# Output projection of batches 2 and 3 on float32 operands, and bv added to v

### What is the reference?

```python
h = x
for _ in range(3):
    a = adj @ h;  av = concat([a, a])
    z = sigmoid(av @ w3.T + w3_b + h @ u3.T + u3_b)
    r = sigmoid(av @ w4.T + w4_b + h @ u3.T + u3_b)
    h = (1 - z) * h + z * tanh(av @ w5.T + w5_b + (r * h) @ u5.T + u5_b)
x1 = layernorm(x + h)
q, k, v = x1 @ Wq + bq, x1 @ Wk + bk, x1 @ Wv + bv        # 8 heads of 32
attn = softmax(q @ k.T / sqrt(32) + (1 - adj) * -1e9)
out = layernorm(x1 + (attn @ v) @ Wo + bo)
```

### What does the change do?

For batches 2 and 3 the projection multiplies oT itself with the float32 Wo that the load left in its staging buffer: per half and block one float32 matmul in place of three fp32r ones, so `o` waits for oT's first half, `ol` for its second, and the steps `oT_hi` and `oT_lo` of these batches are gone. Their bias bv is added by VectorE to v as it leaves PSUM, from a copy of bv in 128 rows that a new load brings into wq's staging buffer. Batches 0 and 1 keep the old form. All engines' orders differ from before, those of the first steps too. FULL_SCORES is empty, and the step `k_lo` stands in no list of ScalarE, so their branches make no instructions.

```diff
@@ -24,6 +24,8 @@
 
 RING = 4
 COPIER = ("AVAVAVAA", "AVAVAVAA", "AVAVAVAV", "AVAVAVVV")
+FULL_PROJECTION = (2, 3)
+FULL_SCORES = ()
...
 TENSOR_ORDER = in_order("""
-    xt:0 warm:3 u:000 ul:000 xt:1 a:000 al:000 u:001 a:001 ul:001 al:001 r:000 rl:000 r:001 rl:001 z:000 z:001
-    v:000 a:100 u:100 w:000 wl:000 al:100 u:101 v:001 w:001 t:000 wl:001 ul:100 a:101 r:100 a:010 ul:101
...
-    ol:10 ol:11 q:30 k:30 vv:30 turn:20 turn:21 turn:22 score:30 turn:23 tri:20 turn:30 mix:20 turn:31
-    score:21 turn:32 turn:33 tri:30 mix:30 score:31 turn:24 turn:25 turn:26 turn:27 turn:34 tri:21
-    mix:21 turn:35 turn:36 o:20 turn:37 o:21 ol:20 ol:21 tri:31 mix:31 o:30 o:31 ol:30 ol:31
+    xt:0 warm:2 u:000 ul:000 xt:1 a:000 al:000 u:001 a:001 al:001 ul:001 r:000 rl:000 r:001 rl:001 z:000 a:100
+    al:100 u:100 z:001 v:000 ul:100 w:000 wl:000 r:100 rl:100 v:100 t:000 v:001 w:001 u:010 a:010 al:010
...
+    wl:121 k:20 q:20 t:121 turn:14 turn:15 turn:16 turn:17 vv:20 tri:11 mix:11 score:20 x1:30 o:10 o:11
+    ol:10 ol:11 q:30 k:30 vv:30 turn:20 turn:21 turn:22 score:30 tri:20 turn:23 mix:20 turn:30 turn:31
+    score:21 turn:32 turn:33 tri:30 mix:30 turn:24 score:31 turn:25 turn:26 turn:27 turn:34 tri:21
+    mix:21 turn:35 o:20 turn:36 ol:20 turn:37 ol:21 tri:31 mix:31 o:30 ol:30 ol:31
 """)
 SCALAR_ORDER = in_order("""
-    x_hi:000 xT_hi:000 hi:u3 hi:adjT x_hi:001 xT_hi:001 a_hi:000 hi:w4 a_hi:001 hi:w3 r_tanh:000
...
-    copy:20 copy:22 exp:30 exp2:30 spread:20 exp:31 exp2:31 exp:32 copy:30 exp2:32 exp:33 exp2:33
-    oT_hi:20 exp:24 copy:32 exp2:24 exp:25 spread:30 exp2:25 exp:26 exp2:26 exp:27 exp2:27 exp:34
-    copy:24 exp2:34 copy:26 exp:35 exp2:35 exp:36 exp2:36 spread:21 exp:37 exp2:37 oT_hi:21 copy:34
-    oT_hi:30 spread:31 oT_hi:31
+    x_hi:000 hi:u3 xT_hi:000 hi:adjT x_hi:001 xT_hi:001 a_hi:000 hi:w4 a_hi:001 hi:w3 r_tanh:000
...
+    spread:11 oT_hi:11 x1T_hi:30 exp:20 exp2:20 exp:21 exp2:21 q_hi:30 exp:22 k_hi:30 exp2:22 exp:23
+    exp2:23 copy:20 copy:22 spread:20 exp:30 exp2:30 exp:31 exp2:31 exp:32 exp2:32 exp:33 exp2:33
+    copy:30 exp:24 copy:32 exp2:24 spread:30 exp:25 exp2:25 exp:26 exp2:26 exp:27 exp2:27 exp:34 exp2:34
+    copy:24 copy:26 exp:35 exp2:35 spread:21 exp:36 exp2:36 exp:37 exp2:37 copy:34 spread:31
 """)
 VECTOR_ORDER = in_order("""
-    x_lo:000 make:power lo:u3 xT_lo:000 xT_full:000 lo:adjT x_lo:001 xT_lo:001 sum:w4 a_lo:000 lo:w4
...
-    copy:23 mask2:31 mask:32 mask2:32 moments2:10 mask:33 oT:20 stats2:11 mask2:33 copy:31 moments2:11
-    var2:10 mask:24 mask2:24 rcp:30 mask:25 copy:33 mask2:25 mask:26 var2:11 mask2:26 oT:30 mask:27
-    norm2:10 mask2:27 mask:34 mask2:34 mask:35 rcp:21 copy:25 mask2:35 copy:27 mask:36 oT_lo:20 mask2:36
-    mask:37 mask2:37 norm2:11 copy:35 oT:21 copy:36 rcp:31 oT_lo:21 copy:37 oT_lo:30 y2:20 y2:21 oT:31
-    stats2:20 stats2:21 oT_lo:31 moments2:20 moments2:21 var2:20 var2:21 y2:30 y2:31 stats2:30 stats2:31
-    moments2:30 norm2:20 var2:30 moments2:31 norm2:21 var2:31 norm2:30 norm2:31
+    xT_lo:000 x_lo:000 lo:u3 lo:adjT xT_full:000 x_lo:001 xT_lo:001 sum:w4 a_lo:000 lo:w4 sum:w3
...
+    mask:23 stats2:10 mask2:23 moments2:10 q_lo:30 y2:11 k_lo:30 v:30 var2:10 rcp:20 copy:21 stats2:11
+    mask:30 mask2:30 mask:31 copy:23 mask2:31 mask:32 mask2:32 mask:33 oT:20 mask2:33 moments2:11
+    copy:31 mask:24 rcp:30 mask2:24 mask:25 copy:33 mask2:25 mask:26 var2:11 mask2:26 oT:30 mask:27
+    mask2:27 mask:34 mask2:34 mask:35 rcp:21 copy:25 copy:27 mask2:35 mask:36 mask2:36 mask:37 norm2:10
+    oT:21 mask2:37 copy:35 norm2:11 copy:36 rcp:31 copy:37 y2:20 stats2:20 moments2:20 y2:21 var2:20
+    oT:31 stats2:21 moments2:21 norm2:20 y2:30 var2:21 stats2:30 y2:31 moments2:30 stats2:31 var2:30
+    moments2:31 norm2:21 var2:31 norm2:30 norm2:31
 """)
 POOL_ORDER = in_order("""
-    npow:020 npow:021 fan:00 x1_bo:00 fan:01 x1_bo:10 npow2:00 fan:10 npow2:01 npow:120 fan:11 npow:121
-    x1_bo:20 fan:20 fan:30 x1_bo:30 npow2:10 fan:21 npow2:11 fan:31 npow2:20 npow2:21 npow2:30 npow2:31
+    npow:020 npow:021 x1_bo:00 fan:00 fan:01 x1_bo:10 fan:10 npow2:00 npow:120 npow2:01 fan:11 npow:121
+    fan:20 fan:30 npow2:10 npow2:11 x1_bo:20 fan:21 fan:31 x1_bo:30 npow2:20 npow2:21 npow2:30 npow2:31
 """)
 DMA_ORDER = in_order("""
     load:x0.0 load:u3 load:adjT load:x0.1 load:w4 load:w3 load:bias load:w5 load:u5 load:x1 load:xT1
-    load:hold load:wk load:wq load:adj load:wv load:wo load:rows store:10 store:11 store:00 store:01
-    store:20 store:21 store:30 store:31
+    load:hold load:wk load:wq load:adj load:wv load:wo load:rows load:bv store:00 store:01 store:10
+    store:11 store:20 store:21 store:30 store:31
 """)
 
 
-def build(nc, x, xT, adj, adjT, w3T, u3T, w4T, w5T, u5T, wq, wk, wv, wo, bo, biases, out):
+def build(nc, x, xT, adj, adjT, w3T, u3T, w4T, w5T, u5T, wq, wk, wv, wo, bo, bv, biases, out):
     f32, f32r = mybir.dt.float32, mybir.dt.float32r
     ALU, ACT = mybir.AluOpType, mybir.ActivationFunctionType
     HC = HEADS * C
@@ -163,6 +164,7 @@
         bo_rows = sb("bo_rows", [P, D])
 
         bias_loaded, adj_loaded, bo_loaded = sem("bias_loaded"), sem("adj_loaded"), sem("bo_loaded")
+        bv_loaded = sem("bv_loaded")
         hi_ready, lo_ready, sum_ready = sem("hi_ready"), sem("lo_ready"), sem("sum_ready")
         w5_summed = sem("w5_summed")
         pair_summed, mask_step = sem("pair_summed"), sem("mask_step")
@@ -331,6 +333,8 @@
         room = [half(t, n) for t in (lanes[1].spare[1], *stage) for n in range(2)]
         staged |= dict(zip(("u3", "u5", "wq", "wk", "wv", "wo", "adjT"), room))
 
+        bv_rows, wo_full = staged["wq"][:, 0, :], staged["wo"]
+
         def half_of(name, n):
             return staged[name][:, n * C:(n + 1) * C, :].rearrange("p c n -> p (c n)")
 
@@ -351,6 +355,10 @@
                     sp.dma_start(mask[:], adj).then_inc(adj_loaded, 16)
                 elif what == "rows":
                     sp.dma_start(bo_rows[:], bo.partition_broadcast(P)).then_inc(bo_loaded, 16)
+                elif what == "bv":
+
+                    sp.wait_ge(lo_ready, order_of["wq"] + 1)
+                    sp.dma_start(bv_rows, bv.partition_broadcast(P)).then_inc(bv_loaded, 16)
                 elif what == "hold":
 
                     sp.wait_ge(lanes[0].h_new, C)
@@ -569,14 +577,17 @@
                             ours = L.copied_by(on, slot, range(h * HEADS_PER_CHUNK))
                             if ours:
                                 wait_copied(pe, L, slot, ours[-1])
+                    qT, kT, terms = L.qT[slot % PAIR], L.kT[slot % PAIR], TERMS
+                    if batch in FULL_SCORES:
+                        qT, kT, terms = [qT[0].bitcast(f32)], [kT[0].bitcast(f32)], TERMS[:1]
                     for n in range(C):
-                        for t, (l, r) in enumerate(TERMS):
+                        for t, (l, r) in enumerate(terms):
                             for k in range(h * HEADS_PER_CHUNK, (h + 1) * HEADS_PER_CHUNK):
                                 last = nc.tensor.matmul(
                                     L.score_bank[k % HEADS_PER_CHUNK][:, n * N:(n + 1) * N],
-                                    L.of_head(L.qT[slot % PAIR][l], k)[:, n * P:(n + 1) * P],
-                                    L.of_head(L.kT[slot % PAIR][r], k),
-                                    start=(t == 0), stop=(t == len(TERMS) - 1))
+                                    L.of_head(qT[l], k)[:, n * P:(n + 1) * P],
+                                    L.of_head(kT[r], k),
+                                    start=(t == 0), stop=(t == len(terms) - 1))
                     last.then_inc(L.scored, 1)
                 if name == "turn":
 
@@ -613,7 +624,15 @@
                                 L.v_sb[slot % PAIR][:, a, of * HEAD_DIM:(of + 1) * HEAD_DIM],
                                 L.probsT[of][:, a, :], start=(a == 0), stop=(a == C - 1))
                     last.then_inc(L.mixed, 1)
-                if name == "o":
+                if name == "o" and batch in FULL_PROJECTION:
+
+                    pe.wait_ge(L.oT_made, at(GROUPS, 0))
+                    wait_copied(pe, L, slot, HEADS - 2)
+                    wait_copied(pe, L, slot, HEADS - 1)
+                    for n in range(C):
+                        nc.tensor.matmul(L.out_bank[n][:, 0:D], L.oT[:, 0, n * P:(n + 1) * P], wo_full[:, 0, :],
+                                         start=True, stop=False, skip_group_check=True)
+                elif name == "o":
 
                     pe.wait_ge(L.oT_hi_made, at(GROUPS, h))
                     if h == 0:
@@ -625,7 +644,11 @@
                             nc.tensor.matmul(L.out_bank[n][:, 0:D], L.oT_parts[l][:, h, n * P:(n + 1) * P],
                                              w_s["wo"][r][:, h, :], start=(h == 0 and t == 0), stop=False,
                                              skip_group_check=True)
-                if name == "ol":
+                if name == "ol" and batch in FULL_PROJECTION:
```

(95 more changed lines are left out.)

### Where does the old version spend its time?

One profiled execution on the slowest core, in us unless ns is written; L12 is line 12 of the kernel. 1 busy time (PEld: TensorE's weight loads), 2 busy tenths in 40 slices (PEclk: granted clock), 3 DMA queues, 4 the chain that ended last, 5 costly groups with the idle time before them and its releaser, 6 DMA issues.

```text
span 184.9 us, 4249 instructions; the slowest of 8 cores (184.1 to 184.9 us)
## 1 busy us (share of the span) xinstructions
PE 172.6 (93%) x1608; PEld 161.5 (87%) x1608; DVE 141.8 (77%) x384; ACT 117.2 (63%) x312; POOL 16.8 (9%) x30
## 2 busy tenths in 40 slices
PE   6799999999999999999999999999999999788960
PEld 6699999999999999999999898999799879557740
DVE  0687768623576997987667787698898999899993
ACT  4447745374785436255719799398598449899810
POOL 1000000000000000110000304001020400042022
PEclk9999999999999999999999999999999999999997
DMA  4995000740000000000000000000000000000203
GB/s 126 225 309 196 0 0 0 165 152 5 0 0 4 0 0 0 4 0 4 0 0 4 0 2 5 0 4 0 0 4 2 0 4 0 0 5 28 87 4 113
DMA packets 4676, 6.70 MB, mean 36 GB/s; under 512 B 560, under 2 KB 3248, under 8 KB 4656
## 3 DMA queue, kind: packets, MB, share of 16 engines
q1 hardware_dynamic: 4656, 6.43, 12.0%
HBM read 5.38 MB, written 1.05 MB: 35 GB/s over the span
## 4 chain that ended last, share of the span: by engine, by line
PE 82%; ACT 6%; DMA 3%; DVE 3%; issue 2%; SPq 1%; POOL 0%; POOLq 0%; DVEq 0%; ACTq 0%
PE gate_bank L399 63%; PE gate_bank L586 6%; DMA x<-x 3%; PE gate_bank L575 3%; PE gate_bank L505 3%; PE gate_bank L611 3%; ACT r_tanh L737 3%; ACT z_tanh L737 2%; PE gate_bank L625 2%; DVE x L901 1%; PE gate_bank L523 1%; PE gate_bank L630 1%; PE gate_bank L595 1%; SPq L359 1%; ACT aT_parts L751 0%
## 5 line engine op out<-in xcount | busy, mean ns | idle before, releaser
L399 PE MATMUL gate_bank<-aT_parts,w_hi 128*128 128x256 f32 x288 | 49.3, 282 | 0.0
L399 PEld LDWEIGHTS gate_bank<-aT_parts,w_hi 128*128 128x128 f32 x288 | 40.2, 188 | 0.3
L399 PE MATMUL gate_bank<-aT_parts,w_lo 128*128 128x256 f32 x144 | 28.6, 280 | 0.0
L399 PEld LDWEIGHTS gate_bank<-aT_parts,w_lo 128*128 128x128 f32 x144 | 22.1, 189 | 0.0
L737 ACT ACTIVATE r_tanh<-r_tanh,stat 128x256 f32<-128x256 f32 x32 | 16.0, 503 | 6.5 <-DVE stat L943 6.5
L399 PE MATMUL gate_bank<-rhT_parts,u_hi 128*128 128x256 f32 x96 | 17.7, 286 | 0.0
L737 ACT ACTIVATE z_tanh<-z_tanh,stat 128x256 f32<-128x256 f32 x32 | 15.9, 502 | 0.0
L943 DVE CUSTOM_DVE_ANT_0 r_tanh<-gate_bank,mask 128x256 f32<-128x256 f32 x32 | 12.1, 418 | 2.9 <-PE gate_bank L575 2.8
L399 PEld LDWEIGHTS gate_bank<-rhT_parts,u_hi 128*128 128x128 f32 x96 | 13.7, 189 | 0.4 <-issue 0.4
L668 ACT ACTIVATE r_tanh<-gate_bank,bias_r 128x256 f32<-128x256 f32 x24 | 10.0, 471 | 6.1 <-PE gate_bank L399 6.1
L654 ACT ACTIVATE aT_parts<-gate_bank 128x512 fp32r<-128x512 f32 x12 | 7.1, 593 | 10.6 <-PE gate_bank L399 10.6
(11 more groups left out here) (147 smaller groups left out, 455.4 us busy)
## 6 DMA issues: line engine op xcount, KB each, us to landing
x<-x SPq DMA_DIRECT2D x4, 256.0 KB, 8.0
out<-x SPq DMA_DIRECT2D x8, 128.0 KB, 2.3
spare_a<-w4T SPq DMA_DIRECT2D x1, 512.0 KB, 7.7
spare_b<-w3T SPq DMA_DIRECT2D x1, 512.0 KB, 8.4
spare_a<-w5T SPq DMA_DIRECT2D x1, 512.0 KB, 10.3
hT<-xT SPq DMA_DIRECT2D x2, 256.0 KB, 9.6
spare_b<-u3T SPq DMA_DIRECT2D x1, 256.0 KB, 3.1
stage<-adjT SPq DMA_DIRECT2D x1, 256.0 KB, 5.1
```

The costliest lines, as they stand in the source:

```text
L399: last = nc.tensor.matmul(psum, left_at(left[l], c), right_at(right[r], c), start=(start and n == 0), stop=(stop and n == wanted[-1]), ski ...
```

### How fast was the old version?

| | |
|---|---|
| time, median of 3 | 187.09 us (186.95 to 187.15) |
| the profiled execution | 186.71 us, span 184.9 us |
| spans of the 8 cores | 184.1 to 184.9 us |
| mean granted TensorE clock of a core | 0.990 to 0.997 |

### What did the forecast say?

TensorE was taken as the limit from 20 to 140 us, a chain of waits across engines in the last 40 us; 0.37 + 0.7 - 0.3 gives 0.8 us, plus 0.2 us beside the chain: 187.1 to 186.1 us, range 185.0 to 187.2.

### Did it help?

| | before | after |
|---|---|---|
| time, median | 187.12 us (186.95 to 187.50) | 189.15 us (188.96 to 189.68) |
| the profiled execution | 186.71 us, span 184.9 us | 189.18 us, span 187.1 us |
| spans of the 8 cores | 184.1 to 184.9 us | 183.7 to 187.1 us |

The account below looks back on a forecast made before the run.

Parts of the forecast that it names:

- The first 20 us: Start of the kernel, before the 20 to 140 us where TensorE was called the limit; the prediction gave it no term.
- The way to the other side: First 140 us: late operands, 0.3 us each, plus 0.3 us in batches 2 and 3 each, give 187.8 us; slower, chance 0.12.
- The sum for the projection: Projections in the last 40 us: 0.37 + 0.7 - 0.3, so 0.8 us saved.
- work that goes beside the chain: VectorE and ScalarE, nearly full from 160 to 175 us, lose work off the chain: 0.2 us saved.
- Whole matmuls: Batch 2's projection on the chain: 4 whole matmuls, 1.72 us, replace 12 rounded parts, 1.40 us; TensorE pays 0.3 us more.
- The last additions earlier: End of the kernel: without rounding and parts, last additions begin at about 178.0 us, not 178.76 us; 0.7 us saved.
- ScalarE's rounding for batch 2: Batch 2's projection: one ScalarE piece on the chain goes away, 0.37 us saved.
- Adding bv at the price of the plain copy: VectorE, adding the bias bv: costs about what the plain copy did.

### Why was the prediction wrong?

**What set the time.** The forecast was 186.1 us, 185.0 to 187.2 us; the kernel took 189.15 us. It became 2.0 us slower because VectorE's list now makes the rests of xT and x (what an operand has beyond its rounded part) ahead of that of u3. Behind a few small matmuls, whose results nothing reads, TensorE does the first four u products, x turned with u3, and then sits idle for 0.7 to 1.2 us until the rest of u3 is there. On some of the cores its clock then stays at, or falls to, 1.2 GHz for several microseconds (0.213 in place of 0.117 us for 256 columns). On four of the five cores so hit it had not risen yet: they ran the four products ahead of the pause in 1.22 us, against 0.74 us at the upper level. Core 2 started the first product of aT (adj @ h, turned) at 17.00 us, against 13.66 us before, and the slowest core is the time; from there to its end it was 1.1 us quicker than before (170.1 against 171.2 us). Putting only the changed first steps of ScalarE and VectorE into the old kernel made it 1.98% slower (190.23 us); moving only VectorE's rest of u3 ahead again, with three small matmuls as in the old kernel, brought the changed kernel from a ratio of 1.0118 to 0.9991.

**The first 20 us, at nothing in the sum: the step that failed.** The prediction says that TensorE is the limit from 20 to 140 us and that the change only reorders its work there; the start, whose orders change too, has no term. A busy share of 119.97 of 120 us says that TensorE never waited in that stretch. It doesn't say how fast the matmuls ran, and it leaves out the first 20 us, where the number of matmul records on core 2 fell from 126 to 96 in about the same busy time (17.30 and 17.02 us), a loss of 3.3 us.

**The way to the other side, operands that come late a few times in the first 140 us, at 0.3 us each, for 187.8 us: right in kind, wrong in size.** One operand came late in the first 10 us, by 0.7 to 1.2 us. On the cores whose clock was up soon behind it that cost about 0.4 us (first product of aT at 13.55 us on core 3, at 13.16 us before). On the others it cost the clock, which the prediction doesn't weigh.

**The small matmul taken out: not weighed.** The change leaves two of the three small matmuls that run right ahead of the first products. The changed kernel with the first steps of ScalarE and VectorE in their old order took 187.16 us with two of them and 186.61 us with three, so the third is worth some 0.6 us there. With the pause left in, two and three can't be told apart (ratios of 1.010 and 1.0118).

**The sum for the projection, 0.8 us, and 0.2 us for work that goes beside the chain: right in direction, a third too much.** With the projection's change alone in the old orders the kernel took 186.72 us, a ratio of 0.9965 (0.9942 to 0.9988), 0.65 us less; the interval, 0.2 to 1.1 us, doesn't rule the forecast 1.0 us out. The trace of core 2 shows 0.42 us of it on the chain of waits that ends last. By terms:

- Whole matmuls, forecast at 1.72 us a projection and 0.3 us more than the rounded parts: 1.73 us measured for batch 2, against 1.63 us for the parts. With the transposes between them the stretch took 2.17 us in place of 2.19 us, so the 0.3 us weren't paid.
- The last additions earlier, by 0.7 us: the first of them started 1.62 us behind the last mix in place of 2.05 us, and the last normalisation 4.83 us in place of 5.25 us, 0.42 us earlier. One half of the old projection had run while VectorE and ScalarE were making the other half; the two whole matmuls that now stand there take 1.06 us on the chain, not 0.86 us, so the second pair starts later than forecast.
- ScalarE's rounding for batch 2, 0.37 us on the chain: gave nothing. ScalarE then waits for VectorE's next masked scores, 1.0 us in place of 0.7 us from 158 to 172 us, and TensorE's transposes that wait for ScalarE ahead of batch 2's last mix start at 170.18 us, as before at 170.12 us.
- Adding bv at the price of the plain copy: right, 0.69 us for either.

**The other remade orders** gained nothing that these runs can tell from zero: with the first steps and the third small matmul put back, the changed kernel took 186.61 us, and with its projection alone in the old orders 186.72 us. In the profiled execution of the changed kernel the end, from the last mix to the start of the last normalisation, is 0.3 us shorter than in the latter (4.51 against 4.83 us).

### What carries over to other kernels?

When an order is remade, read the first microseconds on every core, not only the slowest: count the matmuls in a window, or divide the time from one group's start to the next by the matmuls, since a TensorE at half rate looks as busy as one at full rate (17.02 us with 96 matmuls here, 17.30 us with 126 before). Behind a warm-up keep TensorE fed without a pause: here it was enough to make one operand's rest ahead of two others that were needed later. And a piece of work that is on the chain in a trace is worth its time only if the next thing its engine needs is already there.

### What did the runs show of the hardware?

TensorE's clock can fall back soon after it rose. Core 5 of the changed kernel (two small matmuls in 0.61 us, against 1.06 us on core 2, a pause of 1.08 us, four products at 2.4 GHz, a pause of 1.19 us, and then four at 1.2 GHz), and its granted clock (the column behind the count of matmuls):

```profile
4.79 0.61 PE L668 MATMUL gate_bank<-ident 128*128 128x128 f32 x4
6.48 0.74 PE L407 MATMUL gate_bank<-hT_hi,u_hi 128*128 128x256 f32 x4 [1.08 <-ACT hT_hi L677]
8.40 1.22 PE L407 MATMUL gate_bank<-hT_hi,u_lo 128*128 128x256 f32 x4 [1.19 <-DVE u_lo L799]
```

```profile
8.00:10.00 2.00, 1.60 (x7) 0.53 0.96 321
10.00:12.00 2.00, 2.00 (x13) 0.62 0.96 313
12.00:14.00 2.00, 2.00 (x19) 1.00 1.02 300
```

The granted clock shows the fall, 0.53 and 0.62 of full speed, where the clock had risen before. On core 2 it had not risen, and the same column reads 1.00 in every window of the first 20 us, though it took 0.213 us a product until 14 us; there only the starts of the matmuls show the rate. Which cores are hit differs from one execution to the next: the longest span of the changed kernel's four executions was that of core 2, 7, 1 and 0. The Trainium skill, in "TensorE: Matmul & The Clock Gate", section "Part 1: The HAM clock gate (the "warmup" mystery)", states that the slow level is the default, that activity releases it, and that the moment of the release varies from run to run as the monitor's count isn't tied to the kernel's start; the cores of one execution here, which rose between about 5 and 14 us on the same program, agree, though their first operands also came at different times. The same page of the Trainium skill, in the section "Wait — 56ns, not 53.3ns?", gives columns divided by 1.2 GHz as the distance of matmuls at the slow level, as an estimate 213 ns for 256 columns, and the trace's 0.213 us agrees. Three cores fell behind a pause of 1.19 us, one each in the changed kernel, in it with the third small matmul put back, and in the old kernel with the changed first steps; on all three another pause, of 0.54 to 1.41 us, stood ahead of the four products. Six cores of the same three traces had a pause of 1.18 or 1.19 us but at most 0.26 us ahead of the products, and stayed at the upper level. That is a reading of nine cores; no run tested it, and why the pause keeps the rate low on one core and not on the next stays open.
